# A decoder layer with routed experts: ScalarE makes the half-precision high half of all four hidden chunks of a step

## What was changed

ScalarE makes the high halves of chunks 2 and 3 with a second copy, after the gelu of chunk 3. VectorE no longer makes them (it did so by the maximum of the value with itself, written in half precision). VectorE waits for ScalarE's first copy before the first low half and for the second copy before the second.

```diff
--- before.py
+++ after.py
@@ gelus (ScalarE)
                     ins.then_inc(sem("hidden"), 1)
-                    if f == 1:
+                    if f % 2:
                         wait(act, "down", j - HID_RING + 1)
-                        act.wait_ge(sem("hidden"), NF * j + 2)
-                        act.activation(hid16[j % HID_RING][:, 0:2, 0, :], hid[p][:, 0:2, :], ACT.Copy
+                        act.wait_ge(sem("hidden"), NF * j + f + 1)
+                        act.activation(hid16[j % HID_RING][:, f - 1:f + 1, 0, :], hid[p][:, f - 1:f + 1, :], ACT.Copy
                                        ).then_inc(sem("hid_high"), 1)
@@ hid_first, hid_second (VectorE)
-                dve.wait_ge(sem("hid_high"), j + 1)
+                dve.wait_ge(sem("hid_high"), 2 * j + 1)
                 v.tensor_tensor(h[:, 0:2, 1, :], wide[:, 0:2, :], h[:, 0:2, 0, :], ALU.subtract
                                 ).then_inc(sem("hid_low"), 1)
-                dve.wait_ge(sem("hidden"), NF * j + NF)
-                v.tensor_tensor(h[:, 2:4, 0, :], wide[:, 2:4, :], wide[:, 2:4, :], ALU.max
-                                ).then_inc(sem("hid_high2"), 1)
 
             def hid_second(j):
+
                 h, wide = hid16[j % HID_RING], hid[j % 2]
-                dve.wait_ge(sem("hid_high2"), j + 1)
+                dve.wait_ge(sem("hid_high"), 2 * j + 2)
                 v.tensor_tensor(h[:, 2:4, 1, :], wide[:, 2:4, :], h[:, 2:4, 0, :], ALU.subtract
                                 ).then_inc(sem("hid_low"), 1)
```

## What the kernel has to compute

```python
topv, topi = jax.lax.top_k(logits, TOP_K)                 # 16 experts, 4 per token
w = jax.nn.softmax(topv, axis=-1)
hidden = jax.nn.gelu(jnp.einsum('bld,efd->blef', x, w1) + b1, approximate=False)   # 512 hidden features
exp_out = jnp.einsum('blef,edf->bled', hidden, w2) + b2
fused = jnp.sum(w[..., None] * sel, axis=2)               # sel: the 4 chosen experts' outputs
```

## Where the time went without the edit

| what | value |
|---|---|
| median of 3 runs (lowest to highest) | 587.21 us (586.98 to 588.17) |
| the profiled execution, and its span | 586.31 us, 584.6 us |
| TensorE, share of the span | 83% |
| VectorE | 76% |
| GpSimd | 66% |
| ScalarE | 63% |
| first gelu, last gelu ends | 305.4 us, 528.3 us |

### One profiled run, no edit

The page is one execution under the profiler, slowest core; times in us unless marked ns, Lnnn a source line. Parts: engine busy times, 40 slices in busy tenths (PEclk is TensorE's granted clock), DMA queues, the critical chain, the costliest instruction groups (busy, mean ns, idle before and its releaser), DMA issues. The chain is left out here.

```text
span 584.6 us, 15221 instructions
## 1 busy us (share of the span) xinstructions
PE 487.9 (83%) x4476; PEld 420.1 (72%) x4476; DVE 443.9 (76%) x1140; ACT 369.1 (63%) x859; POOL 386.8 (66%) x406
## 2 busy tenths in 40 slices
PE   3678898989999798988478998999999989893491
PEld 3657786878778686877457887889998989792230
DVE  1668889898989899797747999878787767582174
ACT  0445768587767668666559866778787777581035
POOL 6013524688878688887658777777777777777152
PEclk9999999989999899989769899999999999897696
DMA  7030303151413223231348354466655676682793
GB/s 281 21 102 4 116 19 119 38 160 43 135 63 107 89 88 121 68 98 47 105 80 126 77 139 96 141 101 160 165 146 106 151 162 144 138 177 104 289 337 93
DMA packets 97895, 69.55 MB, mean 119 GB/s; under 512 B 71770, under 2 KB 82658, under 8 KB 96673
## 3 DMA queue, kind: packets, MB, share of 16 engines
q1 hardware_dynamic: 83538, 47.02, 30.4%
q0 software_dynamic: 8768, 17.07, 11.3%
q10 hardware_dynamic: 5520, 4.59, 2.5%
HBM read 28.49 MB, written 23.35 MB: 89 GB/s over the span
## 5 line engine op out<-in xcount | busy, mean ns | idle before, releaser
L726 POOL DMA_INDIRECT parts_dram<-arena x144 | 155.8, 1082 | 43.9 <-issue 38.7
L713 POOL DMA_INDIRECT rows_dram<-rows,pos x128 | 134.0, 1047 | 46.1 <-issue 35.9
L923 ACT ACTIVATE arena<-bank,b_s 128x256 f32<-128x256 f32 (+1 forms) x320 | 123.9, 445 | 46.2 <-PE bank L1498 32.1
L1748 PE MATMUL bank<-w_all,arena 128*128 x512 | 99.8, 221 | 7.1 <-DVE arena L1413 4.2
L1749 PE MATMUL bank<-w_all,arena 128*128 x512 | 99.0, 221 | 0.0
L1750 PE MATMUL bank<-w_all,arena 128*128 x512 | 98.5, 220 | 0.0
L1422 DVE TENSOR_TENSOR arena<-bank,arena 128x256 f32<-128x256 f32 x72 | 30.5, 423 | 43.6 <-PE bank L1750 38.8
L1748 PEld LDWEIGHTS bank<-w_all,arena 128*128 128x128 f16 x512 | 50.2, 98 | 10.6 <-issue 9.0
L1749 PEld LDWEIGHTS bank<-w_all,arena 128*128 128x128 f16 x512 | 50.2, 98 | 2.5 <-issue 0.2
L674 POOL TENSOR_SCALAR_AFFINE_SELECT adt_hi<-dta_g 128x1024 fp32r<-128x1024 f32 x16 | 21.6, 1349 | 43.7 <-DVE dta_g L1065 32.6
L1750 PEld LDWEIGHTS bank<-w_all,arena 128*128 128x128 f16 x512 | 50.4, 98 | 0.0
(11 more groups left out here) (282 smaller groups left out, 1504.0 us busy)
## 6 DMA issues: line engine op xcount, KB each, us to landing
rows<-w_all SPq DMA_DIRECT2D x16, 512.0 KB
arena<-parts_dram SPq DMA_DIRECT2D x8, 1024.0 KB, 7.1
w_stage<-in_w1T_dram SPq DMA_DIRECT2D x16, 256.0 KB, 3.9
w_stage<-in_w2T_dram SPq DMA_DIRECT2D x16, 256.0 KB, 2.6
parts_dram<-arena POOLq DMA_INDIRECT x144
arena<-in_xT_dram SPq DMA_DIRECT2D x4, 512.0 KB, 6.5
xT_g<-in_xT_dram SPq DMA_DIRECT2D x8, 256.0 KB, 3.2
arena<-in_x_dram SPq DMA_DIRECT2D x8, 256.0 KB, 2.9
```

The source lines that it names most:

```text
L713: pool.indirect_dma_start(rows_dram, bass.IndirectOffsetOnAxis(ap=pos[p][:, n:n + 1], axis=0), rows[p][:, t, k, :], None).then_inc(sem(f"r ...
L726: pool.indirect_dma_start(parts_dram, bass.IndirectOffsetOnAxis(ap=dst, axis=0), y_s[j % Y_RING][:, h, :], None, bounds_check=limit, oob_i ...
L923: ins = act.activation(hid[p][:, f, n * width:(n + 1) * width], banks[2 * p + f // 2][:, at:at + width], ACT.Gelu, bias=b1_s[:, bass.ds(e, ...
L1748: mm(ps, hd[:, f, 1, rows_of_h], w2[:, f, 0, :], start=(f == 0), stop=False)
```

## Expected

GpSimd's scatter queue, tied to VectorE's steps, was taken to set the end: plus 6 to 10 us from ScalarE's longer steps, less some 3, about plus 5, tail unchanged. Forecast 592 us, range 584.5 to 599.

## Timing with the edit

Change in run time: +1.5%.

The changed kernel took 595.6 us (median of 4 runs, 593.16 to 599.30) against 587.1 us for the kernel before on the same chip: a ratio of 1.0152, 95% interval 1.0116 to 1.0188. Measured again later, on one chip with other variants, it was 594.5 against 587.6 us, a ratio of 1.010 (1.006 to 1.014). So it is slower, by 1.0 to 1.5%.

The account below looks back on a forecast made before the run.

Parts of the forecast that it names:

- ScalarE becomes the slowest engine of a step, at 2.92 us: Expert steps: two copies need 2 x 1.46 = 2.92 us of ScalarE a step, leaving no idle time; before, 0.54 us idle.
- GpSimd, not ScalarE, sets the end: End of the scatters: GpSimd issues them without a pause until 542.61 us; VectorE's last scaling ends at 532.82.
- The sends stay tied to the step period: GpSimd's sends in expert steps: VectorE holds keep their period at the step's, now 2.92 instead of 2.76 to 2.82 us.
- Which operation holds a send, and how often: Send at 426.43: 1.17 us long, read as held until the VectorE operation before 427.27 ended; one hold a step.
- Plus 6 to 10 us of holds, less some 3 us, in all plus 5: GpSimd's end: 0.10 to 0.16 us over about 60 steps, less stalls the queue hides and early steps' relief.
- the relief of VectorE: Early steps, where VectorE is full: it loses one 0.68 us operation a step, part of the some 3 us deducted.
- The tail behind the last send does not change: After GpSimd's last send: the remaining time to the kernel's end was claimed to stay as before.
- The other side, that fewer VectorE operations free GpSimd (584 us): GpSimd, held less, catches up and ends 2.6 us after a scaling some 4 us later; chance of over 0.2% faster: 0.2.
- 7 us of slack against the end: Expert steps: they could slip some 7 us unseen if GpSimd kept its pace.

## Afterwards

### Why the prediction was right, and where its steps were off

The changed kernel took 595.6 us, 594.5 in a repeat, against about 587.5: the main cause is that VectorE's subtractions hold GpSimd's indirect sends of the results, which ties these sends to the steps, and the second copy makes ScalarE's steps longer. In the two profiles of the changed kernel the sends were held 7.1 and 5.5 us longer than in the one before, which is all by which the stream of sends grew.

- *ScalarE becomes the slowest engine of a step, at 2.92 us.* Right. ScalarE had 0.54 us idle in a steady step of 2.76 to 2.82 us; the second copy took that and more. The changed kernel's median step was 2.91 us.
- *GpSimd, not ScalarE, sets the end.* Right, and the main point. GpSimd issues its two result scatters of a step without a pause and finished 9.8 us after the last scaling in the kernel before. In the changed kernel it finished 15.7 us after it, 11.9 us in a repeat. With ScalarE doing both copies but VectorE's low halves cut to 8 columns, ScalarE was just as full and the kernel took 583.6 us, a ratio of 0.995 to the kernel before instead of 1.010 to 1.015. In the changed kernel a longer ScalarE step matters through what it does to GpSimd.
- *The sends stay tied to the step period.* Right: this is the main cause of the measured loss. A send that starts while VectorE runs a subtraction or maximum on two SBUF inputs is held until it ends. Undisturbed, a pair of sends takes 2.57 us, less than a step; so, as I read it, each step it slides earlier against VectorE's operations until one stops it, and from then on it keeps VectorE's pace. Between 380 and 500 us the median pair was 2.76 us in the kernel before, where most scalings come 2.76 us apart, and 2.91 with a step of 2.91; with the low halves cut to 8 columns it was 2.57 at the same step of 2.91. With two waits swapped ahead of the second copy and nothing else altered, step and pair both fell to about 2.84, and the time fell from 594.5 to 589.7 us.
- *Which operation holds a send, and how often.* Wrong. I took the hold of the send at 426.43 us for a wait on the low half that ends when the maximum begins, near 427.3 us. It was the low half of chunks 2 and 3, which ran when the send started and ended at 426.75; the send ended 0.85 us after that. A send is exposed about 0.1 us after its start, not two thirds of the way through. Nor does the hold stay at once a step: in the changed kernel both sends are held, mostly to 1.15 us, about half of them by each of the two low halves. The forecast of a tie survived this since it needed only some operation that stops the drift.
- *Plus 6 to 10 us of holds, less some 3 us, in all plus 5.* The direction and the net are about right, somewhat small. The steady step grew by 0.15 us (2.76 to 2.91), 9 us over 60 steps, and the stream of sends was 7.2 and 5.5 us longer, so some 2 to 3.5 us were taken off. The whole kernel lost 8.5 us in the first measurement (6.8 to 11.0 by the interval) and 6.9 in the repeat (3.5 to 8.2); the 3.6 us between 592 and 595.6 are in part the spread between these two. I had given the relief of VectorE as one reason for the deduction. By itself it was worth about 4 us (584.0 against 588.4 us with the maximum cut to 8 columns). With the second copy in place little of it shows: at one and the same step of 2.84 us, the kernel with the second copy and no maximum took 2.1 us more than the kernel before (589.7 against 587.6), and the kernel with an extra copy and the maximum kept 2.7 us more (591.2 against 588.4). But each of these two differences is uncertain by some 2 us, so how much of the relief is left stays open.
- *The tail behind the last send does not change.* It was 42.0 us before and 42.1 in the first profile of the changed kernel; in the repeat it was 43.3, and 41.8 to 43.5 in the other variants. What moves it no run showed.
- *The other side, that fewer VectorE operations free GpSimd (584 us).* The mechanism exists: with one copy and only the maximum cut the kernel gained about 4 us, and with all three operations cut it took 572.0 us, for which the last scaling also had to end 10.2 us earlier (522.6 us instead of 532.8). The change did not reach it, since it left two full-size operations in each step, one for each of the two sends.

The measured loss of 7 to 8.5 us thus has two parts. A second copy as such cost 2.1 us (589.7 against 587.6; 0.6 to 3.8 by the interval), at a step of 2.84 us. The order of the waits in front of it cost another 4.9 us by the medians (594.5 against 589.7), 3.6 by the means, by making the step 2.91. Both act through the tied sends: in the profiles the holds grew by 2.3 us for the first part and by another 3.2 for the second.

### What to carry to other kernels

Where a queue of indirect DMAs on GpSimd never pauses, look at the length of each send before asking which compute engine is fullest; here a send of 1.15 us beside one of 0.98 named a collision. Then look at the period of VectorE's operations on two SBUF inputs: in this kernel a longer ScalarE step made the sends slower, although the steps seemed to have 7 us of slack against the end. In a saturated engine the order of two waits can matter, even when one of them has long been met: try the wait that comes last in front of the other, and measure it.

### What the runs showed of the hardware

- An operation on VectorE with two SBUF inputs (128x512, 0.68 us) holds an indirect send of GpSimd that starts behind it. In each of the 141 held sends after 370 us in the traces of the kernel before and the changed one, the operation had begun first and the send ended about 0.85 us after it. Where the two began within 0.03 us of each other (four cases), the send took 0.98 us and VectorE's operation 0.70 to 0.74 us instead of 0.68.
- With these operations cut to 8 columns (0.15 to 0.17 us) none of the 243 sends after 370 us in two runs was longer than 1.02 us. The same 0.85 us says so: an operation that short, begun before the send, is over when the send asks. With one copy and all three operations cut the kernel ran 16 us faster than before.
- Two streams of nearly the same period lock: GpSimd's pair of sends, 2.57 us when free, took 2.76, 2.84 or 2.91 us in the median of 380 to 500 us, in each case the commonest period of the steps. It holds for the steady stretches only; of the 71 pairs in the changed kernel 25 took 2.91 or 2.92 us, and many of the others 2.57 or 3.21.
- The start of a ScalarE copy behind its gelus depended on the order of its two waits: 0.10 us after the gelus with the late wait last, 0.04 us with it first. What in the engine makes the difference no run showed.
